# Loading each layer's first weights during the layer before, and joining group normalisation with its output projection, in an eight-layer kernel

### Which function is being tuned?

```python
x = _layernorm(x + _L0_attn_ref(x, ...))   # linear_attention
x = _layernorm(x + _L0_ffn_ref(x, ...))    # golden_experts
x = _layernorm(x + _L1_attn_ref(x, ...))   # grouped_attention
x = _layernorm(x + _L1_ffn_ref(x, ...))    # top8_experts
x = _layernorm(x + _L2_attn_ref(x, ...))   # latent_attention
x = _layernorm(x + _L2_ffn_ref(x, ...))    # four_bit_ffn
x = _layernorm(x + _L3_attn_ref(x, ...))   # differential_attention
x = _layernorm(x + _L3_ffn_ref(x, ...))    # ternary_ffn
```

```python
mu = jnp.mean(out, axis=-1, keepdims=True)
var = jnp.var(out, axis=-1, keepdims=True)
out = (out - mu) * jax.lax.rsqrt(var + EPS)
gw = gn_weight.reshape(h, 2 * dh)
gb = gn_bias.reshape(h, 2 * dh)
out = out * gw + gb
out = out * (1.0 - LAMBDA_INIT)
return out.reshape(b, s, -1) @ Wo
```

### Which lines change?

Two things are changed. First, six layers have a class derived from `Prefetch`. It names the tiles of the layer's first weights (`SHAPES`) and semaphores (`SEMS`); `place` puts them at the upper end of SBUF before the preceding layer starts, and that layer's SP program calls `nxt.load(sp)`, in golden_experts and four_bit_ffn POOL's program `nxt.split(pool)` too. four_bit_ffn has no such class. ternary_ffn's weights are placed and requested only in the last stage of differential_attention (`LATE`).

```diff
+class GroupedPrefetch(Prefetch):
+    def load(self, sp, g=0):
+        wq = self.env.src["L1_attn_w_q"].rearrange("(c p) e -> p c e", p=P)
...
+        sp.dma_start(self.t["wq_g"][:], wq[:, :, bass.ts(g, self.HPG * self.HD)]).then_inc(loaded, 16)
+        sp.dma_start(self.t["wk_g"][:], wkv[:, :, bass.ts(g, self.HD)]).then_inc(loaded, 16)
+        sp.dma_start(self.t["wv_g"][:], wkv[:, :, self.GROUPS * self.HD:][:, :, bass.ts(g, self.HD)]).then_inc(loaded, 16)
+    def split(self, pool, g=0):
...
+        for n in "kq":
+            raw = t[f"w{n}_g"]
+            nc.gpsimd.tensor_tensor(t[f"w{n}_hi"][:], raw[:], t["zeros"][:].to_broadcast([P, DC, raw.shape[2]]), ALU.add).then_inc(rounded, 1)
...
@@ top8_experts, sync
                 sp.dma_start(down_w[:], src["L1_ffn_w2"].rearrange("e f d -> (e f) d").rearrange("(k p) d -> p k d", p=P)).then_inc(down_loaded, 16)
+
+                if nxt:
+                    nxt.load(sp)
@@ four_bit_ffn, gpsimd
                 nc.gpsimd.tensor_tensor(x_tok[:], x_tok[:], b_down[:].unsqueeze(1).to_broadcast([P, NT, D]), ALU.add).then_inc(biased, 1)
+                if nxt:
+                    nxt.split(pool)
@@ differential_attention, sync
-                load(0, 0)
-                load(1, 1)
                 for i, n in enumerate(("q1", "k1", "q2", "k2")):
                     sp.dma_start(lam_in[:, i], src[f"L3_attn_lambda_{n}"].partition_broadcast(P)).then_inc(lam_loaded, 16)
...
+                sp.dma_start(wo[:], src["L3_attn_Wo"].rearrange("(h p) n -> p h n", p=P)).then_inc(gn_loaded, 16)
@@ program
+PREFETCH = [None, GoldenPrefetch, GroupedPrefetch, TopPrefetch, LatentPrefetch, None, DifferentialPrefetch, TernaryPrefetch]
+LATE = {7}
```

```diff
+            ACT_TILES = range(5, NT)
@@ diff_norm, vector
+                for h in range(HEADS):
+                    if h + 2 < HEADS:
+                        normalise(h + 2)
...
+                    for half in range(2):
...
+                        dve.wait_ge(h_high, n + 1)
+                        nc.vector.tensor_tensor(h_lo[:, h % 2, cols], bank[n % 4], h_hi[:, h % 2, cols].bitcast(F32),
+                                                ALU.subtract).then_inc(h_low, 1)
+                    if h + 1 < HEADS:
+                        shift(h + 1)
@@ diff_norm, gpsimd
+                for h in range(HEADS):
+                    pool.wait_ge(w_high, h + 1)
+                    nc.gpsimd.tensor_tensor(w_scaled[:, h % 2], wo[:, h], gn[:, 0, h:h + 1].to_broadcast([P, D]), ALU.mult).then_inc(w_multiplied, 1)
+                    pool.wait_ge(w_multiplied, h + 1)
+                    nc.gpsimd.tensor_tensor(w_lo[:, h], w_scaled[:, h % 2], w_hi[:, h].bitcast(F32), ALU.subtract).then_inc(w_split, 1)
@@ diff_norm, tensor
+                transposes(0)
+                for h in range(HEADS):
+                    if h + 1 < HEADS:
+                        transposes(h + 1)
+                    pe.wait_ge(h_low, 2 * h + 2)
+                    pe.wait_ge(w_split, h + 1)
+                    if h < HEADS - 2:
+                        for t in range(NT):
+                            last = product(h, t)
+                        last.then_inc(used, 1)
+                pe.wait_ge(shift_low, 1)
+                for t in range(NT):
+                    for h in range(HEADS - 2, HEADS):
+                        product(h, t)
+                    nc.tensor.matmul(acc(t), ones[:], shift_hi[:], start=False, stop=False)
+                    last = nc.tensor.matmul(acc(t), ones[:], shift_lo[:], start=False, stop=t % 2 == 1)
...
+                close.tensor(pe)
@@ diff_norm, scalar
+                for h in range(HEADS):
+                    if h + 2 < HEADS:
+                        normalise(h + 2)
+                        weights(h + 2)
...
+                    for half in range(2):
...
+                        nc.scalar.activation(h_hi[:, h % 2, half * HALF:(half + 1) * HALF], bank[n % 4], ACT.Copy).then_inc(h_high, 1)
-            finish_layer(nc, env, "fin6", HEADS, feat, wo, out=env.out if env.last == 7 else None, whole=False)
```

More of the change, by code:

```diff
@@ L297, in _, with __init__, size, place @@
         def _(sp):
+            if nxt:
+                nxt.load(sp)
             close.sync(sp)
-def linear_attention(nc, env):
+class Prefetch:
+    SHAPES = {}
+    SEMS = ()
+    def __init__(self, nc, env, name):
+        self.nc, self.env, self.name = nc, env, name
+    @classmethod
+    def size(cls):
+        return sum(-(-4 * math.prod(shape[1:]) // 32) * 32 for shape, _ in cls.SHAPES.values())
+    def place(self, top):
+        nc = self.nc
+        nc.sbuf_top = top
+        self.t = {n: nc.alloc_sbuf_tensor(f"{self.name}_{n}", shape, dt, side="right") for n, (shape, dt) in self.SHAPES.items()}
+        self.sem = {n: nc.alloc_semaphore(f"{self.name}_{n}") for n in self.SEMS}
+        self.low = nc.sbuf_top
+    def load(self, sp):
+        pass
@@ L2251, in _ @@
                 context_stats(PAIRS * TURN - 1, TURN - 1, HEADS - 1)
+        if nxt:
+            nc.sbuf_top = nxt.low
         with Stage(nc, "diff_norm") as no:
-            feat = no.sb("feat", [P, HEADS, T])
-            wo = no.sb("wo", [P, HEADS, D])
+            w_hi, w_lo = (no.sb(f"w_{n}", [P, HEADS, D], F32R) for n in ("hi", "lo"))
+            h_hi, h_lo = (no.sb(f"h_{n}", [P, 2, T], F32R) for n in ("hi", "lo"))
+            w_scaled = no.sb("w_scaled", [P, 2, D])
+            w_multiplied = no.sem("w_multiplied")
+            shift_row = no.sb("shift_row", [P, 2, D])
+            shift_hi, shift_lo = (no.sb(f"shift_{n}", [P, D], F32R) for n in ("hi", "lo"))
+            ones = no.sb("ones", [P, P], F32R)
+            zeros = no.sb("zeros", [P, HALF], BF16)
             spread = no.sb("spread", [P, HEADS * NT])
@@ L2296, in _, with transposes @@
                 for i in range(2):
-                    last = nc.tensor.transpose(bank[7][:, i * HEADS:(i + 1) * HEADS], gn_rows[:, i, :], ident[0:HEADS, 0:HEADS])
+                    last = nc.tensor.transpose(bank[3][:, i * HEADS:(i + 1) * HEADS], gn_rows[:, i, :], ident[0:HEADS, 0:HEADS])
                 last.then_inc(gn_made, 1)
-                for h in range(HEADS):
+                pe.wait_ge(cleared, 2)
+                for b in range(4):
+                    nc.tensor.matmul(bank[4 + b], env.identb[:], zeros[:], start=True, stop=False)
+                def transposes(h):
                     pe.wait_ge(normed, h + 1)
@@ L2309, in _, with product @@
                         last.then_inc(feat_made, 1)
+                def product(h, t):
+                    tok = slice(t * P, (t + 1) * P)
+                    return product3(nc, acc(t), (h_hi[:, h % 2, tok], h_lo[:, h % 2, tok]), (w_hi[:, h], w_lo[:, h]), start=False, stop=False)
+                transposes(0)
[14 more added lines that the diff above has]
+                    last = nc.tensor.matmul(acc(t), ones[:], shift_lo[:], start=False, stop=t % 2 == 1)
+                    if t % 2:
+                        last.then_inc(acc_made, 1)
+                close.tensor(pe)
             @block.scalar
             def _(act):
+                nc.scalar.activation(table[:], env.eps[:], ACT.Sqrt)
                 act.wait_ge(vec, 7)
@@ L2315, in _, with weights @@
                 act.wait_ge(gn_made, 1)
-                nc.scalar.activation(gn[:].rearrange("p i h -> p (i h)"), bank[7][:, 0:2 * HEADS], ACT.Copy,
+                nc.scalar.activation(gn[:].rearrange("p i h -> p (i h)"), bank[3][:, 0:2 * HEADS], ACT.Copy,
                                      scale=1.0 - LAMBDA_INIT).then_inc(gn_read, 1)
                 act.wait_ge(gn_read, 1)
-                act.wait_ge(vec, 9)
+                def weights(h):
+                    nc.scalar.activation(w_hi[:, h], wo[:, h], ACT.Copy, scale=gn[:, 0, h:h + 1]).then_inc(w_high, 1)
                 def normalise(h):
@@ L2522, in program @@
         env.bank = [env.psum[:, i, :] for i in range(8)]
-        for layer in LAYERS[:last]:
+        top = nc.sbuf_top
+        sizes = [p.size() if p else 0 for p in PREFETCH] + [0]
+        ahead = [p(nc, env, f"ahead{i}") if p else None for i, p in enumerate(PREFETCH)] + [None]
+        for i, layer in enumerate(LAYERS[:last]):
+            nxt = ahead[i + 1] if i + 1 < last else None
+            if nxt:
+                if i + 1 in LATE or (i + 1) % 2 == 0:
+                    nxt.place(top)
+                else:
+                    nxt.place(top - max(sizes[i], sizes[i + 2]))
+            alive = [p.low for p in (ahead[i], nxt) if p and (p is not nxt or i + 1 not in LATE)]
+            nc.sbuf_top = min(alive + [top])
             with nc.cleanup_on_exit():
-                layer(nc, env)
+                layer(nc, env, ahead[i], nxt)
 LAYERS = [linear_attention, golden_experts, grouped_attention, top8_experts, latent_attention, four_bit_ffn, differential_attention,
           ternary_ffn]
+PREFETCH = [None, GoldenPrefetch, GroupedPrefetch, TopPrefetch, LatentPrefetch, None, DifferentialPrefetch, TernaryPrefetch]
```

(1 more changed line is left out.)

351 lines of the change are left out of this document (217 added, 134 removed).

### What did one profiled run look like?

The page is one execution under the profiler, slowest core; times in us unless marked ns, Lnnn a source line. Parts: engine busy times, 40 slices in busy tenths (PEclk is TensorE's granted clock), DMA queues, the critical chain, the costliest instruction groups (busy, mean ns, idle before and its releaser), DMA issues. The chain is left out here.

```text
span 1870.2 us, 27151 instructions
## 1 busy us (share of the span) xinstructions
PE 1581.6 (85%) x9441; PEld 1288.6 (69%) x9441; DVE 1041.8 (56%) x2034; ACT 878.2 (47%) x1895; POOL 395.5 (21%) x377
## 2 busy tenths in 40 slices
PE   7589959999989789995688669679999999985866
PEld 6468846766769668884466446658888888874855
DVE  3554535365363534445477640457877888766354
ACT  3343324444453333333466413346666666658433
POOL 0034531011004054542735000301101100000400
PEclk9789979999999799997799867899999999988968
DMA  1151120000000353311345020000000000001010
GB/s 55 40 154 46 46 62 18 17 0 17 0 0 0 105 136 102 90 46 30 55 59 65 5 52 0 21 13 15 18 17 8 17 17 8 9 1 45 0 47 23
DMA packets 76092, 68.12 MB, mean 36 GB/s; under 512 B 32176, under 2 KB 67208, under 8 KB 76016
## 3 DMA queue, kind: packets, MB, share of 16 engines
q1 hardware_dynamic: 71312, 62.73, 12.6%
q0 software_dynamic: 4704, 4.40, 1.9%
HBM read 56.46 MB, written 1.21 MB: 31 GB/s over the span
## 5 line engine op out<-in xcount | busy, mean ns | idle before, releaser
L2115 ACT ACTIVATE diff_att_probs<-psum,diff_att_neg_max 128x512 f32<-128x512 f32 x256 | 174.7, 697 | 26.9 <-DVE diff_att_neg_max L2177 26.9
L2177 DVE TENSOR_REDUCE diff_att_neg_max<-psum 128x2 f32<-128x1024 f32 x128 | 153.1, 1217 | 24.3 <-PE psum L2015 24.3
L99 PE MATMUL psum<-fin_w_hi,fin_h_hi 128*128 128x256 f32 x352 | 108.7, 309 | 45.2 <-POOL fin_w_lo L266 45.2
L2036 PE MATMUL psum<-diff_att_v_tok,diff_att_mixed_t 128*128 128x128 f32 x1024 | 127.5, 279 | 0.8 <-ACT diff_att_mixed_t L2121 0.8
L2036 PEld LDWEIGHTS psum<-diff_att_v_tok,diff_att_mixed_t 128*128 128x128 f32 x1024 | 124.2, 195 | 4.4 <-issue 1.8
L99 PEld LDWEIGHTS psum<-fin_w_hi,fin_h_hi 128*128 128x128 f32 x352 | 74.9, 213 | 49.4 <-DVE fin_h_lo L278 49.4
L100 PE MATMUL psum<-fin_w_lo,fin_h_hi 128*128 128x256 f32 x352 | 106.4, 302 | 0.0
L101 PE MATMUL psum<-fin_w_hi,fin_h_lo 128*128 128x256 f32 x352 | 106.0, 301 | 0.0
L1175 ACT ACTIVATE gqa_probs<-psum,gqa_neg_max 128x128 f32<-128x128 f32 (+3 forms) x128 | 66.5, 525 | 70.7 <-DVE gqa_neg_max L1207 70.7
L1207 DVE TENSOR_REDUCE gqa_neg_max<-psum 128x1 f32<-128x128 f32 (+3 forms) x128 | 53.8, 482 | 82.3 <-PE psum L1125 81.2
L689 POOL TENSOR_TENSOR top_scaled<-top_scaled,top_wb 128x512 f32<-128x512 f32 x48 | 65.7, 1374 | 137.2 <-DVE top_scaled L668 87.4
(11 more groups left out here) (435 smaller groups left out, 4482.1 us busy)
## 6 DMA issues: line engine op xcount, KB each, us to landing
top_wb<-top_w_dram SPq DMA_DIRECT2D x16, 384.0 KB, 4.1
golden_wb<-golden_w_dram SPq DMA_DIRECT2D x8, 512.0 KB, 4.2
top_wb<-top_w_dram SPq DMA_DIRECT2D x16, 256.0 KB, 4.0
mla_att_k_feat<-mla_att_parts SPq DMA_DIRECT2D x56, 64.0 KB, 4.4
mla_att_q_own<-mla_att_parts POOLq DMA_DIRECT2D x112, 32.0 KB, 3.5
top_w_nat<-in_L_ffn_w SPq DMA_DIRECT2D x16, 192.0 KB, 3.0
top_w_nat<-in_L_ffn_v SPq DMA_DIRECT2D x16, 192.0 KB, 4.2
top_down_w<-in_L_ffn_w SPq DMA_DIRECT2D x1, 3072.0 KB, 13.5
```

The source lines that it names most:

```text
L99: nc.tensor.matmul(out, s_hi, m_hi, start=start, stop=False)
L2036: last = nc.tensor.matmul(bank[6][:, qt * P:(qt + 1) * P], mixed_t[:, u % 2, kt, qt * P:(qt + 1) * P], v_tok[:, slot, b * QT + kt, :], sta ...
L2115: last = nc.scalar.activation(probs[:, qt, m, :], bank[2 * (qt % 2) + m], ACT.Exp, bias=neg_max[:, qt, m:m + 1], accum_out=row_sum[:, qt, ...
L2177: nc.vector.tensor_reduce(neg_max[:, qt, :], psum[:, 2 * (qt % 2):2 * (qt % 2) + 2, :], AX.X, ALU.max, negate=True).then_inc(maxed, 1)
```

### What were the times without the change?

| | |
|---|---|
| time, median of 3 runs | 1868.95 us (1864.26 to 1869.68) |
| the profiled execution: time, span in the trace | 1871.95 us, 1870.2 us |
| busy share: PE, DVE, ACT, POOL | 85%, 56%, 47%, 21% |
| granted TensorE clock, mean | 0.915 of full speed |

### What was expected?

PE was taken to bound the whole, with time to be had where it stands idle or slow. Terms summed to 50.0 us, 21 of them from the joined stage: 1868.95 - 50.0 = 1819 us, range 1804 to 1836.

### What happened to the run time?

The edit saved 2.5% of the run time.

The changed kernel takes 1819.25 us (median of four runs, 1817.83 to 1826.24), the kernel before 1867.87 us in the same runs; the ratio is 0.975 with a 95% interval of 0.972 to 0.9779. The profiled execution of the changed kernel was the longest of its four: 1826.24 us, a span of 1824.5 us, where the others' spans were 1816.0 to 1817.9. So the two traces differ by 45.7 us and the medians by 48.6.

A forecast was written before the change was run, and what follows sets the result against it.

The forecast's parts named there:

- joined stage: Norm and projection of differential_attention in one stage: PE paces it, last product near 1764.8 instead of 1786.25, 21 us saved.
- differential_attention: Layer start: six requests leave, so lambda's input and `k_hi` come earlier; 3.0 us saved (2.5 to 6).
- golden_experts: Layer start: router begins earlier, first expert product at 94.4 against 101.05; 6.6 us saved (3.6 to 7).
- second rival: Layer starts meet the next wait, half of 29 us lost: 1833, chance 0.11; golden_experts and grouped_attention supposedly without second waits.
- grouped_attention: Layer start: clearing, loading and split move into golden_experts, PE begins at about 267.45 against 278.67; 11.2 us saved.
- top8_experts: Layer start: transpose 1.6 us earlier, less for 13 requests queued before the routing store; 1.2 us saved (0 to 1.7).
- latent_attention: Layer start: PE's transposes stop waiting, DVE's clearing is late next; 4.0 us saved (1 to 5).
- four_bit_ffn: Nothing prefetched for it; POOL's split for differential_attention fits before PE needs the result: 0 (without cover, up to 5 us).
- PE's time per head: Joined stage: 8 transposes and 24 products per head, 3.96 us, the longest of the engines.
- The lead-in: Joined stage: from 1689.86, ACT's tiles and copies and DVE's subtraction come first; first product near 1696.5.
- DVE's term: Joined stage: DVE takes 3.1 us per head, with five tiles at 0.257 us, two subtractions and one `shift_row` step.
- The first rival: Joined stage: POOL and DVE exclude each other and pace it, 4.5 us per head: 1828, up to 1836; chance 0.17.

The follow-up runs named there:

- joined_only: The changed kernel, but every layer requests and splits its first weights itself at its own start; joined norm and projection kept: 1844.52 us, ratio 0.9866.
- better: Changed kernel plus DVE's copies before clearing in latent_attention, and four_bit_ffn's first weights and lambda's vectors requested a layer earlier: 1802.74 us, ratio 0.966.
- warm_diff: Changed kernel plus ten unread products behind differential_attention's first six, filling PE's wait for lambda: 1812.76 us, ratio 0.9718.
- pool_double: Changed kernel with POOL's product of weights and group norm done twice per head in the joined stage: 1817.16 us, ratio 0.9723.
- drop_wlo: Changed kernel without the products with the output weights' low part, which POOL still makes: 1808.45 us, ratio 0.9685.

### Why the prediction came out

The total was right (1819 forecast, 1819.25 measured), and most of its terms were. That it came within 1 us is luck in part: the joined stage gave 2.7 us more than forecast, and differential_attention's attention 3.9 to 6.4 less, with the wrong sign; other terms were off by up to 4.5 us in the traces.

- *golden_experts*: the first product came 6.8 us earlier (forecast 6.6), 7.2 within its layer, but the layer is only 4.6 shorter. PE then waits for DVE, 0.36 us at 105.64 and 1.54 at 110.21 (`low_w`); in the trace of before no wait stands at these two places. Where the other 0.7 us went was not followed. The second rival's "have none in the rows" was wrong here.
- *grouped_attention*: the start gave 11.0 us (forecast 11.2). The further 4.7 in the trace are within the spread of executions: eleven traces with the new start have the layer between 342.0 and 348.8, 345.4 in the mean, and joined_only, with the old start, has it at 356.9 where before's trace has 361.0. 356.9 less 345.4 is 11.5, 361.0 less 345.4 is 15.6; two traces with the old start are too few to tell more.
- *top8_experts*: 1.2 us can't be told in a stretch that varies by 5. The routing store was not held up by the 13 requests: these left SP by 628.3, the store at 631.5, 23.1 us behind the layer's start where it was 23.5. That part of the bound was not needed.
- *latent_attention*: 3.7 (forecast 4.0); what is late next is DVE's clearing, as said, and moving it behind the copies gave 5 us more (better).
- *four_bit_ffn*: 0, as said.
- *differential_attention* is the step that failed: "That request leaves six places of 0.5 us earlier: **3.0 us**". `k_hi` did come 3.4 us earlier in its layer, but the attention lost 3.4 (in two other executions 0.9), since PE's early start and its wait for lambda left the clock low for some 23 us and not for 10. The prediction had named the slow clock after each start in the second rival, and gave it no price here; warm_diff shows it. Of the 3.4 us, 2.5 are the difference between the stretch's two values and belong to the clock at its end.
- *The joined stage*: right in mechanism, 24 us instead of 21. PE paces, without waits between the heads, at 3.74 us per head; the term that was mis-sized is PE's time per head, 3.74 us and not 3.96, most of it the eight transposes, 0.79 us and not 0.99. The lead-in was 1 us longer (first product 11.6 us after the stage's start, forecast 10.5; the first 16 transposes took 3.67 us at the slow clock), the loop over the first 14 heads 53.4 us and not the 57.4 of the sum with its 2 us for the clock, the final products as forecast (7.9), `Closing` 0.7 longer. DVE's term was wrong too, without effect: 3.4 us per head and not 3.1, since a tile takes 0.42 us beside POOL and not the 0.26 that the prediction's signs had.
- *The first rival* (the lock paces, 1828 to 1836): the lock is there, 0.42 for 0.26 us per tile, and pool_double and drop_wlo show that it is next behind PE, but only where POOL's operations fall beside DVE's tiles or the step of `shift_row`.
- *ternary_ffn*: 3.2 (forecast 3.5).

### What carries over to other kernels?

Weights that the next layer needs first can be loaded, and split, in the layer before; what it gives is the time from the old first instruction to the next thing that is late (DVE's clearing, lambda, a merge), so look that up in the trace before counting the whole wait. An early start followed by a gap can cost as much as the start gave, when the clock stays low: move the late input too, or give PE something to do. When POOL and DVE are brought together by earlier data, set the order of the two by hand where one of them is short and urgent.
